# Attention of a four-block transformer: the order of the next item's Q and K against narrow turns and output

**Trace summary.** How to read it: one execution, slowest core, us unless ns; L and a number is a source line. 1 busy time by engine, 2 the same in 40 slices (tenths; PEclk the granted TensorE clock), 3 DMA queues, 4 the chain that set the end, 5 groups by cost and what they waited for, 6 DMA issues and landing times. The chain is left out here.

```text
span 1589.2 us, 24988 instructions
## 1 busy us (share of the span) xinstructions
PE 1338.5 (84%) x8579; PEld 1104.6 (70%) x8579; DVE 907.3 (57%) x2631; ACT 721.3 (45%) x1900; POOL 452.4 (28%) x568
## 2 busy tenths in 40 slices
PE   5899999999966089999999912889999999996786
PEld 4677777777755078899999911667777778774554
DVE  4787887877775000101101025678778787786776
ACT  4556666566642022222222202446666566664653
POOL 2633223232221700021121152542222222222352
PEclk9999999999995589999999965899999999997798
DMA  6530000000002225554555323100000000002000
GB/s 136 143 106 1 15 1 2 1 2 1 1 20 95 103 91 184 169 188 173 187 185 177 133 84 95 40 1 1 1 1 2 2 1 2 1 1 61 1 27 27
DMA packets 60660, 97.78 MB, mean 62 GB/s; under 512 B 27037, under 2 KB 50490, under 8 KB 54554
## 3 DMA queue, kind: packets, MB, share of 16 engines
q1 hardware_dynamic: 48634, 53.62, 11.0%
q0 software_dynamic: 8112, 41.91, 7.4%
q10 hardware_dynamic: 3792, 0.67, 0.3%
HBM read 83.86 MB, written 19.45 MB: 65 GB/s over the span
## 5 line engine op out<-in xcount | busy, mean ns | idle before, releaser
L649 POOL TENSOR_TENSOR att_probs<-att_probs,att_rsum 128x384 f32<-128x384 f32 x320 | 216.7, 698 | 608.1 <-DVE att_rsum L876 607.5
L734 ACT ACTIVATE att_probs<-att_s,att_negmax 128x256 f32<-128x256 f32 (+3 forms) x512 | 264.8, 527 | 171.5 <-DVE att_negmax L871 171.4
L1409 ACT ACTIVATE ex_a<-ex_h,g_small 128x256 f32<-128x256 f32 x184 | 87.3, 474 | 324.8 <-PE ex_h L1480 324.8
L1428 DVE TENSOR_SCALAR ex_t<-ex_t,g_small 128x256 f32<-128x256 f32 x46 | 22.9, 539 | 350.1 <-DMA g_small<-small_rows,g_owner 189.1
L1480 PE MATMUL ex_h<-ex_t,g_w 128*128 128x256 f32 x736 | 209.2, 408 | 1.1 <-DVE ex_t L1428 1.1
L1071 PE MATMUL att_ring<-ident,att_probs 128*128 128x128 f32 x1280 | 176.8, 280 | 22.7 <-DVE att_pT L895 11.9
L1480 PEld LDWEIGHTS ex_h<-ex_t,g_w 128*128 128x128 f32 x736 | 190.6, 331 | 6.5 <-DVE ex_t L1428 1.5
L1493 PE MATMUL ex_y<-g_w,ex_a 128*128 128x256 f32 x736 | 188.6, 379 | 0.0
L1071 PEld LDWEIGHTS att_ring<-ident,att_probs 128*128 128x128 f32 x1280 | 137.2, 141 | 65.3 <-issue 33.1
L1088 PE MATMUL att_ring<-att_pT,att_v 128*64 128x256 f32 (+1 forms) x1536 | 154.1, 350 | 0.0
L1493 PEld LDWEIGHTS ex_y<-g_w,ex_a 128*128 128x128 f32 x736 | 143.2, 195 | 14.3
(11 more groups left out here) (292 smaller groups left out, 2692.6 us busy)
## 6 DMA issues: line engine op xcount, KB each, us to landing
g_w<-in_L_ffn_fc_w SPq DMA_DIRECT2D x16, 1024.0 KB, 5.2
ex_rows<-sent_rows SPq DMA_DIRECT2D x23, 256.0 KB, 2.9
made_rows<-ex_y SPq DMA_DIRECT2D x23, 256.0 KB, 2.1
x_sb<-in_x SPq DMA_DIRECT2D x4, 512.0 KB, 5.9
out<-x_sb SPq DMA_DIRECT2D x4, 512.0 KB, 2.9
sent_rows<-in_x SPq DMA_DIRECT2D x1, 1792.0 KB, 22.1
c_rows<-in_ctx SPq DMA_DIRECT2D x3, 512.0 KB, 5.2
g_small<-small_rows SPq DMA_DIRECT2D x8, 134.0 KB, 5.5
```

Of the source, the lines that this page charges most:

```text
L649: pool.tensor_tensor(prob_tile(j, h), prob_tile(j, h), rsum[:, j, h:h + 1].to_broadcast([P, width[j]]), ALU.mult).then_inc(pool_norm_ready, 1)
L734: act.activation(prob_tile(j, h), s_ps[i % 2][:, h, 0:width[j]], ACT.Exp, bias=negmax[:, j, h:h + 1], accum_out=sums[:, j, h:h + 1], scale ...
L1409: act.activation(a_sb[:, n % RING, :], h_ps[n % 4][:, 0:BLOCK], ACT.Gelu_apprx_tanh, bias=g.b1(j, s)).then_inc(a_ready, 1)
```

**Timings so far.**

| what | value |
|---|---|
| time, median of 3 runs | 1592.23 us (1589.21 to 1592.63) |
| profiled execution: time, span | 1591.12 us, 1589.2 us |
| TensorE busy in the span | 1338.5 us (84%) |
| VectorE, ScalarE, GpSimd busy | 907.3, 721.3, 452.4 us |
| causal attention, 240 to 340 us: TensorE, VectorE, ScalarE busy; clock | 96.65, 79.81, 63.13 us; 1.00 |
| banded attention, 1300 to 1400 us: the same | 98.37, 79.71, 62.94 us; 1.00 |
| TensorE's named waits, 150 to 460 us | 10.7 us in 28 waits |
| TensorE's named waits, 1150 to 1440 us | 10.5 us in 12 waits |
| a banded item: scores 0 begin, the turns behind scores 1 begin, output begins | 1302.37, 1303.70, 1304.77 us |

**Reference program.**

```python
x = x + L0_xattn(layernorm(x), ctx, ctx, ...)     # 16 heads of 64, causal, biases
x = x + L0_ffn(layernorm(x), ...)                 # 8 experts, top 2
x = x + L1_xattn(layernorm(x), ctx, ctx, ...)     # 16 heads of 64, |i - j| <= 128, no biases
x = x + L1_ffn(layernorm(x), ...)                 # adapters

# each attention
q, k, v = per-head projections of layernorm(x), ctx, ctx
scores = mask(q @ k.T / 8)
out = (softmax(scores) @ v) @ W_O
```

**Change tried.** In all five lists (the ring's order and those of ScalarE, VectorE and TensorE) the jobs of the first half of an item change places. TensorE makes Q and K of the next item directly behind scores 0 and 1, then the turns of query tiles 2 and 3 of the item before, then the output of the item before that. ScalarE rounds Q and K between the exponentials of tiles 0 and 1, and copies its share of the turns behind them. VectorE takes both maxima first, then the low parts of Q and K, the reciprocal and the norm of tile 0, and only then copies its share of the turns and adds the output to x. No instruction is added or removed. The ring's neighbours four places apart change with the order.

```diff
--- before.py
+++ after.py
@@ -458,12 +458,12 @@
         jobs += [("UT", 0, 0), ("UT", 0, 1), ("K", 0), ("Q", 0)]
         for n in range(N):
             b, p = divmod(n, NP)
+            if n + 1 < N:
+                jobs += [("Q", n + 1), ("K", n + 1)]
             if n >= 1:
                 jobs += [("T", n - 1, q) for q in t_of[2] + t_of[3]]
             if n >= 2:
                 jobs += [("O", n - 2, 0), ("O", n - 2, 1)]
-            if n + 1 < N:
-                jobs += [("Q", n + 1), ("K", n + 1)]
             jobs += [("V", unit) for unit in v_units(n)]
             if first and b + 1 < B and p in CT_AT:
                 jobs.append(("CT", b + 1, CT_AT.index(p)))
@@ -770,14 +770,14 @@
                 q_of(0)
                 for n in range(N):
                     b, p = divmod(n, NP)
+                    exp_of(n, 0)
+                    if n + 1 < N:
+                        q_of(n + 1)
+                        k_of(n + 1)
+                    exp_of(n, 1)
                     if n >= 1:
                         for q in t_of[2] + t_of[3]:
                             turn_of(n - 1, q)
-                    exp_of(n, 0)
-                    exp_of(n, 1)
-                    if n + 1 < N:
-                        q_of(n + 1)
-                        k_of(n + 1)
                     for unit in v_units(n):
                         v_of(unit)
                     if first and b + 1 < B and p in CT_AT:
@@ -934,20 +934,19 @@
                     b, p = divmod(n, NP)
                     more = n + 1 < N
                     max_of(n, 0)
+                    max_of(n, 1)
+                    if more:
+                        q_of(n + 1)
+                        k_of(n + 1)
+                    rsum_of(n, 0)
+                    norm_of(n, 0)
                     if n >= 1:
                         for q in t_of[2] + t_of[3]:
                             turn_of(n - 1, q)
-                    max_of(n, 1)
+                    rsum_of(n, 1)
                     if n >= 2:
                         add_out(n - 2, 0)
                         add_out(n - 2, 1)
-                    if more:
-                        q_of(n + 1)
-                    rsum_of(n, 0)
-                    norm_of(n, 0)
-                    if more:
-                        k_of(n + 1)
-                    rsum_of(n, 1)
                     if first and b + 1 < B and p in CT_AT:
                         ct_of(b + 1, CT_AT.index(p))
                     if b + 1 < B and p in UT_AT:
```

**Forecast.** TensorE was taken to bound both attentions (busy 97 and 98 of 100 us). Losses of 21 us causal and 24 us banded sum to 45, taken as 40 because some hide: 1632 us predicted, range 1600 to 1656.

**Effect.** The kernel now needs 3.6% more time.

The changed kernel takes 1648.34 us (median of 4 runs, 1647.49 to 1649.3) against 1591.28 us (now with a fourth run of the kernel before): a ratio of 1.036, with a 95% interval of 1.0342 to 1.0378. That is 57 us slower. The span of the profiled execution went from 1589.2 to 1647.3 us, with the same 24988 instructions.

The account below looks back on a forecast made before the run.

Parts of the forecast that it names:

- the main cause: Both attentions: TensorE can lose by waiting for banks of the ring; sum 45 us, taken as 40; chance of slower 0.85.
- Q's bank in the causal block: Causal attention: the first output needs Q's bank, free at 338.9, TensorE there at 338.5 us; wait 0.4 us a plain item.
- the first narrow turn's in the banded block: Banded attention: the second output needs this bank, copied last by VectorE at 1309.5 us; TensorE would be there at 1308.3.
- 21 us forecast: Causal attention: the loss over all items, 32 x 0.4 + 8 = 21 us.
- both terms: Causal attention: 0.4 us in each of 32 items, plus 8 us for items where VectorE comes late.
- 8 us more in all: Causal attention: the extra for items with VectorE late from layer norm work, one item in four.
- about 1 us more: Causal attention: extra wait per item where VectorE comes late from layer norm work, one item in four.
- 24 us forecast: Banded attention: the loss over all items, 32 x 0.75 = 24 us.
- a subtraction: Banded attention: 0.35 us an item of old waits, replaced by the new wait, taken off 1.1 us.
- The loss of a plain item: Banded attention: 1.1 us an item, TensorE at 1308.3 us waiting for the first narrow turn's copy at 1309.5.
- The way to the other side: Earlier exponentials let VectorE and ScalarE run ahead, new and old bank waits vanish: 1580 us; chance of faster 0.08.
- the prediction put 0.3: Causal attention: without the turn's copy ahead of it, the second wide exponential was put 0.3 us earlier.

**Why the prediction was right on the main cause and small on the size.**

**The main cause, stalls for banks of the PSUM ring.** The results of TensorE's jobs go through a ring of four PSUM banks, and a job waits until the one four places ahead of it has been read out. The kernel went from 1591.28 to 1648.34 us because TensorE now asks for banks that are still being read. In the causal block the first half of the output projection asks for Q's bank; in the banded block its two halves ask for the banks of K and of the first narrow turn, and in items near layer norm work the third narrow turn asks for Q's. The prediction named Q's bank in the causal block and the first narrow turn's in the banded block, and gave 1632 us with a range of 1600 to 1656; it did not name the other two waits of the banded block. With the narrow turns and their copies put back ahead of Q and K, and the rounding of Q and K left between the wide exponentials, the kernel took 1589.42 us: there the output takes banks that were copied early. With the output alone put back ahead of Q and K it took 1609.61 us: the 0.37 us stall of the causal output was gone, but V now came too soon for K's bank in the banded block, and the weighted sum waited for a late copy in the causal block. So it is not the place of the rounding by itself that costs, but which job stands four places behind which, how soon it comes, and how late the bank is read. For the first narrow turn only the last of these changed: the second half of the output stood four places behind it before the change too, and its copy now stands behind the norm.

**The causal block: 21 us forecast, 30.1 measured; both terms were too small.** A plain item, one away from layer norm work, was to stall 0.4 us and grew by 0.63, from 13.10 to 13.73 us. The stall for Q's bank was sized well, 0.37 us. Not in the sum were 0.09 us for Q, which now starts straight behind the scores (1.49 instead of 1.40 us from start to start), 0.09 for V, which now starts at 261.44 us, just behind the end (261.38) of the copy that frees its bank, and 0.07 for the output; no run isolates these three. Items with late VectorE work were to lose 8 us more in all. Seven of the 31 intervals between successive items, those near layer norm work and in the first batch, lost 13.7 us more than a plain one. The step that failed is "about 1 us more": in an item behind the statistics of the layer norm VectorE reached the first maximum only after 3.7 us of them (296.35 to 300.04 us), TensorE's stall was 3.50 us, and the 12 matmuls of the output then ran at a granted clock of 0.52, near the lower of its two levels (1.2 and 2.4 GHz), taking 2.72 us instead of 1.49. The first and the last four intervals gave 3.6 us back. That is 31 x 0.63 + 13.7 - 3.6 = 29.6 of the 30.1 us.

The Trainium skill, in "TensorE: Matmul & The Clock Gate", section "HAM oscillation — how this bites in real kernels", tells of waits for DMA between bursts of matmuls, behind which TensorE falls back to half its clock, so that the next burst starts slow. The trace agrees for a wait for a bank: 1.00 ahead of the wait of 3.50 us, 0.52 behind it, 1.00 again from 307.8 us.

**The banded block: 24 us forecast, 28.3 measured; a subtraction was wrong.** The loss of a plain item was put at 1.1 us (the terms given for it make 1309.52 - 1308.34 = 1.18) and measured at 1.06 (12.70 to 13.76): 0.52 in the turns and at the first half of the output, 0.46 ahead of its second half, 0.10 at the start of Q. The prediction named the wait of the second half alone, for the copy of the first narrow turn. The first half's wait for K's bank comes out of the same time: without it, TensorE would have stood longer ahead of the second half for the same copy (in the item shown it ends near 1313.6 us, and the second half begins at 1313.67); no run shows this by itself. The prediction then took off 0.35 us an item for old waits that the new ones would replace. But the old waits stood in a few items near layer norm work (from 1200 to 1300 us three waits, 3.4 us in all); the plain items had none to give back. An average over items of two kinds was used for the plain kind. So the 31 intervals between successive items lost 31 x 1.06 = 32.9 us; the first two and the last four gave 5.8 back, and the rest, those near layer norm work above all, added 1.2, which makes the 28.3. Behind the statistics the third narrow turn now waits 1.8 to 1.9 us for Q's bank, where the output waited 1.6 to 1.7 us before; that wait stood in no term of the prediction. With the copies of the turns put ahead of the norm on VectorE, the second of the two stalls went and 13 us came back (1635.39 us), the causal block unchanged. That confirms the second stall as one for the first narrow turn's bank. The waits for K's and Q's banks are read from the trace, which names the low parts of K and Q as what ended them.

**The way to the other side** that the prediction named, exponentials that run ahead and free the banks in time, did not come. Without a copy ahead of it, the second wide exponential began 0.16 us earlier after the first score (3.12 instead of 3.28 us; the prediction put 0.3), and ScalarE's rounding still has to follow it.

**What the trace under-reports.** TensorE's named wait for Q's bank in a plain causal item is 0.18 us, but the item lost 0.37 us there. The rows of neighbouring matmuls overlap (0.27 us long, 0.11 us apart), and the start-to-start times of neighbouring jobs give the real loss. TensorE's busy time even rose, from 1338.5 to 1371.4 us, while its instructions stayed the same.

**What to carry to other kernels.**

In a ring of banks the program order of the jobs is also the list of who waits for whom. For each job, name the one that had its bank, and compare the time at which the engine comes with the time at which the last reader ends, step by step; a job with a long way out (exponential, rounding, low part) needs long jobs behind it, and short turns do not fill the gap. The same four banks cost 57 us or nothing, depending on the order alone. Do the sum for plain items and for late items apart, and do not spread the waits of the late ones over all.

The Trainium skill, in "Perfetto Trace Analysis", section "Optimization Strategy", says that the same gap repeating on the engine that should be saturated can mean that there isn't enough SBUF or PSUM for the next tile. The trace agrees that banks were what the gaps waited for (0.37 us in each plain causal item); in this case another order on the same four banks removed them.

**What the runs showed of the hardware.**

An idle stretch of 3.50 us on TensorE was followed by a stretch at a granted clock of 0.52 (304.40 to 307.80 us): matmuls of 256 columns then followed each other at 0.21 us instead of 0.12. For 12 matmuls that is 2.72 - 1.49 = 1.2 us on top of the wait. Stalls of about 0.4 us in each item left the clock at 1.00 (in the banded stretch from 1300 to 1400 us of the changed kernel, too).

Shorter waits went both ways. In the changed kernel's banded block a wait of 1.86 us that ended at 1297.19 us was followed by a granted clock of 0.55 (1297.20 to 1301.00 us), one of 1.79 us that ended at 1412.73 by 0.57 (1413 to 1417 us), and one of 1.86 us that ended at 1182.50 by 1.00. Against the kernel before, the intervals with these waits grew by 1.79 and 1.98 us where the clock fell, and by 0.91 us where it did not.
